# Attention keys' edge part on GpSimd, and six unread products a strip on TensorE

## The diff under test

GpSimd takes over the addition of the edge part (`keys`): behind the gather of strip k it adds that of strip k-4, by a plain addition of two 128 x 320 operands in fp32. The factor 0.1 moves to the place where the edge records are first filled, as a scale of ScalarE's copy there. VectorE's `keys` goes, and its steps are put in another order. On TensorE a new step at the end of each strip of the scores does six products of 256 columns into a piece of PSUM that nothing reads.

```diff
--- before.py
+++ after.py
@@ -685,7 +685,7 @@
                 pool.indirect_dma_start(out=kd_g[:, k * C8:(k + 1) * C8], out_offset=None, in_=kdc,
                                         in_offset=bass.IndirectOffsetOnAxis(ap=map_b[:, k:k + 1], axis=0)).then_inc(kdb_gathered, 16)
 
-            def gather(tab, w, map_, used, base, used_too=None):
+            def gather(tab, w, map_, used, base, used_too=None, after=None):
 
                 for k in range(NS):
                     if k >= 8:
@@ -695,6 +695,8 @@
                     o = k % 8
                     pool.indirect_dma_start(out=arena[:, scratch_at + o * w:scratch_at + (o + 1) * w], out_offset=None, in_=tab,
                                             in_offset=bass.IndirectOffsetOnAxis(ap=map_[:, k:k + 1], axis=0)).then_inc(gathered[o], 16)
+                    if after is not None:
+                        after(k)
 
             def spread_stored(sp_no, layer=None):
                 for s in range(4):
@@ -705,9 +707,18 @@
             spread_stored(0)
             gather(ed_g, ROWG, map_a, gt["mj"], 0)
 
+            def keys(l, k):
+
+                pool.wait_ge(gathered[k % 8], chunks_landed(l * 2 + 1, k, k))
+                pool.wait_ge(e_loaded[k % 4], landed(l + 1, k, k, 4))
+                v = rows8[:, k % 8, :, 0:R]
+                pool.tensor_tensor(v, v, edge4[:, k % 4, 0:C8 * R].rearrange("p (j c) -> p j c", c=R), ALU.add).then_inc(at["keys"], 1)
+
             def layer(l):
                 spread_stored(l + 1, l)
-                gather(ed_k, ROW, map_a, at["prod"], l * NS)
+                gather(ed_k, ROW, map_a, at["prod"], l * NS, after=lambda k: keys(l, k - 4) if k >= 4 else None)
+                for k in range(NS - 4, NS):
+                    keys(l, k)
                 hold(pool, "pool", (at["prod"], l * NS + NS))
                 gather(ed_h, ROW, map_a, at["ph"], l * NS, used_too=at["pd"])
 
@@ -758,7 +769,7 @@
 
             def fill(k, s):
                 hold(act, "act", (scattered[s], (k - s) * (16 * CQ // U)), (ea_staged[s], (k - s) * (16 // U) + 16))
-                act.activation(stg4[0:EP, s, :, 0:R], ea_p4[0:EP, s, :, 0, :], ACT.Copy).then_inc(q["filled"], 1)
+                act.activation(stg4[0:EP, s, :, 0:R], ea_p4[0:EP, s, :, 0, :], ACT.Copy, scale=0.1).then_inc(q["filled"], 1)
                 act.activation(stg4[0:EP, s, :, C_KS:C_KS + 2], ksd3[0:EP, bass.ds(k * CQ, CQ), :], ACT.Copy).then_inc(q["filled"], 1)
                 act.activation(stg4[0:EP, s, :, C_CUT], w_e[0:EP, bass.ds(k * CQ, CQ)], ACT.Copy).then_inc(q["filled"], 1)
 
@@ -1239,7 +1250,12 @@
                                          s_turn[:, r * P:(r + 1) * P], start=True, stop=True)
                     last.then_inc(at["bc"], 1)
 
-                walk(nc, pe, NS, [(2, turn_s), (0, pick_src(l * 2, WK, 0, at["prod"], base), True), (2, spread_s)], (PE_ENGINE, blk_a))
+                def keep_busy(k, s):
+
+                    for n in range(6):
+                        pe.matmul(psv[:, 2, 256:512], identb[:, :], tab_d[:, 0:256], start=True, stop=True)
+
+                walk(nc, pe, NS, [(2, turn_s), (0, pick_src(l * 2, WK, 0, at["prod"], base), True), (2, spread_s), (0, keep_busy)], (PE_ENGINE, blk_a))
 
             def sums(l):
                 base = l * NS
@@ -1796,13 +1812,6 @@
                     dve.wait_ge(at["red"], base + k + 1)
                     dve.tensor_tensor(sc[:, (2 * r + 1) * C8:(2 * r + 2) * C8], sc[:, 2 * r * C8:(2 * r + 1) * C8], sch[:, r, 0:C8, 1], ALU.subtract).then_inc(at["mid"], 1)
 
-                def keys(k, s):
-                    s4 = s % 4
-                    dve.wait_ge(gathered[s % 8], chunks_landed(l * 2 + 1, k, s))
-                    dve.wait_ge(e_loaded[s4], landed(l + 1, k, s, 4))
-                    dve.scalar_tensor_tensor(rows8[:, s % 8, :, 0:R], edge4[:, s4, 0:C8 * R].rearrange("p (j c) -> p j c", c=R), 0.1,
-                                             rows8[:, s % 8, :, 0:R], ALU.mult, ALU.add).then_inc(at["keys"], 1)
-
                 def masked(k, s):
                     hold(dve, "dve", (at["bc"], base + k + 1), (at["not"], base + k + 1))
 
@@ -1818,7 +1827,7 @@
                     o = nmax[:, bass.ds(b, 1)]
                     dve.tensor_tensor(o, gm[:, r:r + 1], o, ALU.max).then_inc(at["max"], 1)
 
-                walk(nc, dve, NS, [(0, keys), (4, READ), (1, products), (4, raised, True), (3, masked), (1, middles), (3, peak)], (DVE_ENGINE, blk_a))
+                walk(nc, dve, NS, [(1, products), (4, READ), (4, raised, True), (3, masked), (1, middles), (3, peak)], (DVE_ENGINE, blk_a))
                 dve.wait_ge(at["max"], base + NS)
 
             def sums(l):
```

## The program it belongs to

```python
for i in range(L):                                    # L = 4
    Q = _ln(h @ Wq[i], gq[i], bq[i])
    K = _ln(h @ Wk[i], gk[i], bk[i])
    qi = Q[src]
    kj = K[dst]
    score = (qi * kj).sum(-1) + 0.1 * (edge_attr * qi[:, :RBF]).sum(-1) + logm[dst]
    smax = jax.ops.segment_max(score, src, num_segments=N)
    es = jnp.exp(jnp.minimum(score - smax[src], 20.0))
    denom = jax.ops.segment_sum(es, src, num_segments=N)
    alpha = es / (denom[src] + 1e-10)
    ...
```

## Baseline

| | |
|---|---|
| median of 3 runs | 17165.84 us (17143.16 to 17166.98) |
| the profiled execution | 17162.17 us, span 17160.4 us |
| PE busy | 12843.8 us, 75% |
| DVE busy | 13332.3 us, 78% |
| ACT busy | 7498.3 us, 44% |
| POOL busy | 5972.0 us, 35% |
| mean granted clock of TensorE | 0.69 |

### Profiler output for the unedited kernel

One profiled execution on the slowest core, in us unless ns is written; L12 is line 12 of the kernel. 1 busy time (PEld: TensorE's weight loads), 2 busy tenths in 40 slices (PEclk: granted clock), 3 DMA queues, 4 the chain that ended last, 5 costly groups with the idle time before them and its releaser, 6 DMA issues. The chain is left out here.

```text
span 17160.4 us, 643102 instructions
## 1 busy us (share of the span) xinstructions
PE 12843.8 (75%) x194380; PEld 10825.3 (63%) x194381; DVE 13332.3 (78%) x32211; ACT 7498.3 (44%) x22660; POOL 5972.0 (35%) x5353
## 2 busy tenths in 40 slices
PE   2899999806544888778877888788886677677686
PEld 1677777705444776767766776767776666566576
DVE  4677777567888799778977798779978877578876
ACT  0333333114444555755565556755574212047520
POOL 0777777280221033402332033302341242504316
PEclk9999999999555955586555855586555555595555
DMA  9222222624786688858885788758886754559846
GB/s 357 49 54 55 55 54 54 31 77 166 221 218 164 252 221 224 259 177 237 221 246 176 253 221 230 244 192 231 218 272 200 229 161 160 132 212 313 250 148 172
DMA packets 3886573, 3177.04 MB, mean 185 GB/s; under 512 B 2472820, under 2 KB 3258774, under 8 KB 3886350
## 3 DMA queue, kind: packets, MB, share of 16 engines
q1 hardware_dynamic: 2883486, 1490.02, 33.4%
q0 software_dynamic: 364096, 862.51, 17.5%
q10 hardware_dynamic: 638768, 821.84, 13.3%
HBM read 2026.60 MB, written 1144.88 MB: 185 GB/s over the span
## 5 line engine op out<-in xcount | busy, mean ns | idle before, releaser
L1178 PE MATMUL ps<-arena 128*128 x56160 | 3120.6, 208 | 821.1 <-DVE arena L1706 399.3
L1178 PEld LDWEIGHTS ps<-arena 128*128 128x128 bf16 x56160 | 2672.9, 103 | 1269.2 <-issue 1117.5
L1214 PE MATMUL ps<-arena 128*128 128x49 bf16 x56160 | 2714.5, 217 | 1011.9 <-DVE arena L1736 664.3
L1214 PEld LDWEIGHTS ps<-arena 128*128 128x128 fp8e4 x56160 | 2462.2, 118 | 1171.3 <-issue 1139.4
L1199 PE MATMUL ps<-arena 128*128 x37440 | 1937.4, 209 | 987.4 <-DVE arena L1706 460.9
L1706 DVE TENSOR_SCALAR arena<-arena,iota_row 128x1024 bf16<-128x1024 uint8 x2600 | 1956.9, 753 | 843.5 <-PE ps L1178 823.0
L875 ACT ACTIVATE arena<-ps 128x392 f32<-128x392 f32 (+1 forms) x3900 | 1711.4, 481 | 1820.5 <-PE ps L1178 1801.9
L1199 PEld LDWEIGHTS ps<-arena 128*128 128x128 bf16 x37440 | 1674.0, 113 | 1303.7 <-issue 1219.6
L696 POOL DMA_INDIRECT arena<-chunk_keys,map_a x1040 | 982.9, 945 | 4122.3 <-DMA chunk_rows<-arena 2221.5
L675 POOL DMA_INDIRECT edge_records<-arena x1600 | 1978.6, 1237 | 691.6 <-issue 465.1
L1720 DVE TENSOR_TENSOR arena<-arena 128x392 f32<-128x392 f32 x2340 | 1330.3, 568 | 438.3 <-PE ps L1214 301.4
(11 more groups left out here) (307 smaller groups left out, 18814.1 us busy)
## 6 DMA issues: line engine op xcount, KB each, us to landing
arena<-node_hot_a SPq DMA_DIRECT2D x2340, 256.0 KB
chunk_keys<-arena ACTq DMA_DIRECT2D x1820, 196.0 KB, 1.9
chunk_rows<-arena ACTq DMA_DIRECT2D x1040, 196.0 KB, 2.1
arena<-edge_hot_a SPq DMA_DIRECT2D x1560, 128.0 KB
chunk_gated<-arena ACTq DMA_DIRECT2D x520, 324.0 KB, 2.2
arena<-edge_records SPq DMA_DIRECT2D x1040, 160.0 KB
arena<-edge_records SPq DMA_DIRECT2D x520, 196.0 KB
arena<-edge_hot_b SPq DMA_DIRECT2D x780, 128.0 KB
```

What stands on the lines that cost most here:

```text
L1178: last = pe.matmul(psv[:, 2 * r + j // tpb, (j % tpb) * w:(j % tpb + 1) * w], ht4[:, s, j * P:(j + 1) * P], tab_d[:, bass.ds(b * (3 * 2 * ...
L1214: last = pe.matmul(psv[:, bank + r, 0:WK], he4j[:, s % 4, j, :], low_part(i, s, j), start=j == 0 and i == 0, stop=j == C8 - 1 and i == 2)
```

## Timing with the edit

Run time went up by 5.0%.

The changed kernel takes 18,022.23 us (median, 18,007.45 to 18,032.37) against 17,166.41 us (17,143.16 to 17,186.03) for the kernel before in the same runs: ratio 1.0501, 95% interval 1.0489 to 1.0512. It is 5% slower, 856 us.

A forecast was written before the change was run, and what follows sets the result against it. The prediction took VectorE to pace the scores at 2.82 us a strip, TensorE close behind. With the full clock it took 2.57 us, 0.25 us less times 1040 strips, 260 us, giving 16,905 us, range 16,720 to 17,190.

The forecast's parts named there:

- The step that failed: the clock: Scores, TensorE: six added products a strip were expected to bring the clock from 0.50 to full, costing 0.75 us there.
- The slow case: Scores: clock stays at 0.50, TensorE's strip becomes 2.74 + 1.5 = 4.2 us, kernel about 18,600 us; slower had chance 0.22.
- VectorE alone could go at 2.41 us: Scores: without its keys, 0.41 us from start to start, VectorE's strip could fall from 2.82 to 2.41 us.
- the 0.41 us: Scores, VectorE: time a strip, from start to start, of the keys that the change removes.
- The gain at the full clock: Scores: at full clock a strip takes 2.57 us, 0.25 us less, which over 1040 strips is 260 us.
- GpSimd's addition: Scores: estimated at 0.7 to 1.2 us a strip behind the 945 ns gather, off the path with four strips of lead.
- The transfers' bound: Scores: transfers need 0.88 of 2.82 us, 2.48 us a strip, which caps the gain.

The follow-up runs named there:

- the short addition: Addition on GpSimd, no unread products, block-number read first; GpSimd adds 4 columns instead of 40, against that kernel with all 40: 16,932.19 us, ratio 0.9822 to the kernel before.

## Afterwards

### Why the prediction was wrong

**The step that failed: the clock.** The forecast, 16,905 us with a range of 16,720 to 17,190, rested on the unread products bringing TensorE to 1.00 in the scores. They did not: the stage starts with two idle stretches of TensorE of 6.5 us each, the clock falls to 0.50 there, and it stays at 0.50 for the 950 us of each stage, although behind the start the records show TensorE busy 50.00 of 50.00 us. At 0.50 the six products of 256 columns take 1.39 us of a strip that TensorE now paces, 3.66 us against 2.83 us, and 4 times 260 strips of 0.83 us more are about 863 us, the loss of 856 us. That the six products alone are the cause is shown: with them alone, the addition left on VectorE, the ratio was 1.0493; with the addition moved and no such products it was 1.0003. Nor were the idle stretches at the start all that kept the clock down: with 70 more unread products ahead of a stage's first picks and 70 in its second strip it reached 1.00 and kept it for 55 us in the first layer and 27 to 34 us in the others, and the ratio was 1.05 all the same.

The Trainium skill says, in "TensorE: Matmul & The Clock Gate", section "What's actually happening", that the throttled state is the default and that activity releases it. The trace agrees only in part: the next layer's spread stage, which starts at about 7,680 us, has 1.00 back by 7,690 us, while over 900 us of gapless records in the scores regained nothing (length, TensorE busy and its products, PEclk, DMA share, GB/s):

```profile
7680.00:7690.00 10.00, 7.76 (x121) 0.75 0.28 103
7690.00:7700.00 10.00, 8.43 (x144) 1.00 0.63 229
```

A busy TensorE in the records, whose ends are modelled, is no promise of the full clock.

**The slow case was named, and mis-sized.** The prediction had "the clock stays at 0.50" as the strongest way to the other side, with 4.2 us a strip and 18,600 us, but only 0.22 for slower. Its sum was an idle time of 0.42 us, picks of 1.29, spreading of 1.03 and unread products of 1.5 us. Measured from start to start, there was no idle time (the 0.42 was one strip's; the mean of the kernel before was 0.32), the picks took 1.12, the spreading 0.96 and the products 1.39 us, and the turn, which the sum had left out, 0.21: the strip was 3.68 us and the time 18,022 us.

**"VectorE alone could go at 2.41 us" was wrong as well.** With the addition moved and no unread products, VectorE paced the strip at 2.72 us where nothing disturbed it and at 2.84 us in the mean, and the kernel took 17,245 us against 17,251 us. The diff puts VectorE's steps in another order too, and the prediction passed over that: the read of the strip's block number, which had lain behind the addition of the edge part, came to lie behind the reduction, and its time showed (reduction to running maximum 0.62 us against 0.48, from there to the subtraction 0.28 us against 0.11). With the addition moved, no unread products and that read put ahead of VectorE's products, the kernel took 16,933 us against 17,238 us, ratio 0.9822. That shows where most of the expected gain had gone: some 0.30 of the 0.41 us was given back by one changed place in a list.

**The gain at the full clock was too high.** The sum for it was 2.57 us a strip, paced by TensorE. While the clock was at 1.00 in the kernel with the added products at the start, TensorE needed 2.18 us a strip where it had no gap, and VectorE, its read exposed, paced the strip at 2.71 us undisturbed and 2.79 us in the mean of eight strips. So the full clock would have given this kernel about 0.04 us a strip, an estimate of some 40 us over 1,040 strips from these eight, and not 260.

**A wait between engines that the prediction didn't have.** While GpSimd adds, VectorE's instructions with two inputs in SBUF wait: the running maximum never took over 181 ns before and took up to 1,493 ns with the addition moved; with the read put first, all 181 running maxima of over 220 ns ran beside an addition. The Trainium skill states this in "SBUF — State Buffer", section "Who interferes with whom": a VectorE instruction with two SBUF inputs contends with a GpSimd instruction that reads SBUF, through shared ports that are an exclusive lock. The trace agrees: with the read put first the two small instructions took 484 ns a strip beside an 818 ns addition, and 319 ns beside a 267 ns one. There it does not set the time: with the short addition the kernel took the same 16,932 us. The likely reason is that the transfers (share 1.00) and TensorE (483 of 500 us) come next, at 2.50 us a strip. With the read in its late place the step from 2.72 to 2.84 us goes together with these waits, but no run took them away there.

**What was right.** GpSimd's addition was put at 0.7 to 1.2 us and took 0.82, and the strip does not wait for its result: VectorE waited 0.9 us of 500 for it. The transfers' bound of 2.48 us a strip fits the 2.50 us with the short addition, though TensorE was nearly full there too and no run parts the two.

**What stays open.** Why TensorE at 0.50, with no gaps in its records, doesn't get 1.00 back in this loop isn't known, and whether more or other products would bring it wasn't tried. At the stage's very start 4.9 us of picks and unread products without a gap did bring 1.00, as TensorE fell idle, in three of the four layers. In the kernel with the added products at the start the clock fell, in all four layers, behind a strip in which GpSimd's addition had held VectorE's subtraction for 0.72 to 1.29 us (0.17 undisturbed) and TensorE had stood idle for 0.90 to 1.32 us around its turn. That is not a proof of the cause: ahead of the second 70 products of the fourth layer TensorE stood idle for 0.35, 0.54 and 0.47 us in a row and kept 1.00, and no run had those products without GpSimd's addition.

### What to carry to other kernels

Work added to win a clock is a bet whose price is paid at the low clock: price it there first, and read in a window of the very stage whether the clock came. When a step leaves an engine's list, look at what had been hidden behind it: here a register read came out and ate most of the gain, and moving it by one place was worth 1.8%. And split a change of two parts before believing either: one part lost 5%, and the other, which gained nothing as it stood, wins 1.8% with the read in its better place.

### What the hardware showed that was not expected

- TensorE's clock stayed at 0.50 for over 900 us with records busy 50.00 of 50.00 us, four times over; after dense products at the start it held 1.00 for 27 to 55 us, those products included, fell behind a strip with 0.90 to 1.32 us of idle time, and stayed low.
- At the full clock the 24 picks of 49 columns took 0.91 us to the next step (0.72 where TensorE had no gap), at the half clock 1.12 to 1.29 us: more than half in either case. The eight products of 128 columns went from 0.96 to 0.55 us, the six of 256 from about 1.39 to 0.76, and a whole strip of TensorE without a gap from 3.67 to 2.18.
- A 128x1 maximum on VectorE took up to 1,493 ns beside an 0.82 us addition on GpSimd, against at most 181 ns without one.
